# Moving the running sum of layer 2 from SBUF into a PSUM bank taken from the a groups

**Profile.** The page is one execution under the profiler, slowest core; times in us unless marked ns, Lnnn a source line. Parts: engine busy times, 40 slices in busy tenths (PEclk is TensorE's granted clock), DMA queues, the critical chain, the costliest instruction groups (busy, mean ns, idle before and its releaser), DMA issues.

```text
span 1719.8 us, 28321 instructions
## 1 busy us (share of the span) xinstructions
PE 1660.5 (97%) x7072; PEld 1317.1 (77%) x7072; DVE 1546.0 (90%) x4814; ACT 1394.2 (81%) x4571; POOL 1502.4 (87%) x1158
## 2 busy tenths in 40 slices
PE   0899999999999999999999999999999999999998
PEld 0678777877877877777777787787787778778775
DVE  1799899999999999999999999999999999999894
ACT  1688888888888888888888888888888888888894
POOL 7899999999999999999989999999999997787782
DMA  3311121112211221121221122121212112111100
GB/s 75 73 49 65 53 68 61 61 48 66 72 47 51 65 71 48 63 60 39 82 65 44 55 59 73 50 65 57 61 64 59 48 55 80 46 48 62 58 1 0
DMA packets 66943, 97.51 MB, mean 57 GB/s; under 512 B 8601, under 2 KB 25529, under 8 KB 66778
## 3 DMA queue, kind: packets, MB, share of 16 engines
q1 hardware_dynamic: 58586, 91.49, 15.5%
q0 software_dynamic: 8192, 4.21, 2.9%
HBM read 89.38 MB, written 6.30 MB: 56 GB/s over the span
## 4 chain that ended last, share of the span: by engine, by line
PE 95%; POOL 2%; ACT 1%; DVE 1%; issue 1%; DMA 0%; DVEq 0%; ACTq 0%
PE d_bank L791 14%; PE a_bank L791 13%; PE a_bank L792 13%; PE a_bank L793 13%; PE d_bank L793 13%; PE d_bank L792 13%; PE l_bank L773 6%; POOL landing L314 2%; PE l_bank L777 2%; PE l_bank L778 2%; PE l_bank L779 2%; PE l_bank L782 1%; PE a_bank L883 1%; ACT scaled L410 1%; PE a_bank L872 0%
## 5 line engine op out<-in xcount | busy, mean ns | idle before, releaser
L410 ACT ACTIVATE scaled<-a_bank,e_ring 128x128 f32<-128x128 f32 x4096 | 1165.6, 378 | 244.1 <-PE a_bank L793 236.3
L654 DVE SCALAR_TENSOR_TENSOR mixed<-d_bank,e_ring,scaled 128x128 f32<-128x128 f32 x4096 | 1123.5, 339 | 107.8 <-ACT scaled L410 105.1
L318 POOL TENSOR_TENSOR pair<-mixed 128x512 f32<-128x512 f32 x512 | 660.4, 1305 | 115.6 <-DVE mixed L654 100.8
L791 PE MATMUL a_bank<-w1h,p_hi 128*128 128x512 f32 x1024 | 452.2, 442 | 0.0
L791 PE MATMUL d_bank<-w1h,p_hi 128*128 128x512 f32 x1024 | 400.8, 391 | 4.1 <-DVE mixed L654 4.1
L792 PE MATMUL a_bank<-w1l,p_hi 128*128 128x512 f32 x1024 | 399.8, 390 | 0.0
L793 PE MATMUL a_bank<-w1h,p_lo 128*128 128x512 f32 x1024 | 399.7, 390 | 0.0
L793 PE MATMUL d_bank<-w1h,p_lo 128*128 128x512 f32 x1024 | 399.2, 390 | 0.0
L792 PE MATMUL d_bank<-w1l,p_hi 128*128 128x512 f32 x1024 | 398.8, 390 | 0.0
L318 POOL TENSOR_TENSOR a_sum<-pair 128x512 f32<-128x512 f32 x256 | 342.4, 1337 | 20.1
L314 POOL DMA_INDIRECT landing<-in_tbl,ids_all x256 | 261.1, 1020 | 47.1 <-issue 15.9
(11 more groups left out here) (126 smaller groups left out, 1078.3 us busy)
## 6 DMA issues: line engine op xcount, KB each, us to landing
xb<-x_rows SPq DMA_DIRECT2D x310, 256.0 KB
landing<-in_tbl,ids_all POOLq DMA_INDIRECT x256, 3.9
x_rows<-x_t SPq DMA_DIRECT2D x32, 128.0 KB
x_rows<-x_t SPq DMA_DIRECT2D x32, 64.0 KB
landing<-in_wt SPq DMA_DIRECT2D x1, 512.0 KB, 6.4
e_ring<-in_wt SPq DMA_DIRECT2D x1, 512.0 KB, 10.5
mixed<-in_w_pairs SPq DMA_DIRECT2D x1, 256.0 KB, 3.2
mixed<-in_w_swapped SPq DMA_DIRECT2D x1, 256.0 KB, 3.0
```

The source lines that it names most:

```text
L318: nc.gpsimd.tensor_tensor(out_, in0, in1, ALU.add).then_inc(pool_summed, 1)
L410: last = nc.scalar.activation(scaled[:, at % (2 * HALF), h * N:(h + 1) * N], a_bank[bank_no(t, at)][:, h, :], ACT.Copy, scale=e_ring[:, t ...
L654: last = nc.vector.scalar_tensor_tensor(out=mixed[:, slot, cols], in0=d_bank[bank_no(t, at)][:, h, :], scalar=e_ring[:, t % (2 * TPB), fie ...
L791: nc.tensor.matmul(o, p_hi[:, par, cols], hi, start=True, stop=False)
```

**Old kernel.**

| what | value |
|---|---|
| median of 3 runs | 1721.65 us (1721.17 to 1722.61) |
| profiled execution, its own time | 1721.8 us |
| its span in the profile | 1719.8 us |
| TensorE matmul busy | 1660.5 us (97%) |
| VectorE busy | 1546.0 us (90%) |
| ScalarE busy | 1394.2 us (81%) |
| GpSimd busy | 1502.4 us (87%) |
| chain of waits that ended last, TensorE's share | 95% |
| TensorE's granted clock in every stretch | 1.00 |
| weight loads waiting for a d bank, 200 to 1650 us | 6.8 us, 18 times, none over 0.4 us |
| the same, 1650 to 1720 us | 6.0 us, 5 times, up to 2.2 us |

**Reference program.**

```python
e = jnp.stack([tbl_0[ids[:, 0]], ..., tbl_31[ids[:, 31]]], axis=1)      # (1024, 32, 32)

def _cin_forward(inputs, filters):        # filters: (32*32, 128), (32*128, 128)
    x0 = inputs
    prev = inputs
    outs = []
    for W in filters:
        z = jnp.einsum('bhd,bmd->bhmd', x0, prev)
        b, h, m, d = z.shape
        z = z.reshape(b, h * m, d)
        cur = jnp.einsum('bpd,pn->bnd', z, W[0])
        cur = jax.nn.relu(cur)
        prev = cur
        outs.append(cur)
    result = jnp.concatenate(outs, axis=1)
    return jnp.sum(result, axis=-1)

h = jnp.concatenate([z, dense_ctx], axis=1)     # (1024, 256 + 16)
h = jnp.maximum(h @ W_top1 + b_top1, 0.0)
h = jnp.maximum(h @ W_top2 + b_top2, 0.0)
y = h @ W_top3
```

**Patch.**

`sum2` becomes a PSUM tensor of one bank. The a groups have two banks instead of three and the d groups keep three, with their turns counted apart. The last addition of each eight tiles writes into a new SBUF tensor `rows2`, from which the fold reads. The first transposes and the base of tile 1, which used the third a bank before the loop, use the bank of `sum2`; the first two a groups wait for layer-1 products that were read from their banks.

```diff
--- before.py
+++ after.py
@@ -38,7 +38,7 @@
 HG = C // N
 GROUPS = F // HG
 HALF = GROUPS // 2
-BANKS = 3
+A_BANKS, D_BANKS = 2, 3
 FIRST_BANK = 2
 PAIRS = DG * HALF
 
@@ -102,7 +102,7 @@
         a_part = sb("a_part", [P, 2, DG, N])
         sum1 = sb("sum1", [P, 2 * C])
         zeros = sb("zeros", [P, C])
-        sum2 = sb("sum2", [P, DG * N])
+        rows2 = sb("rows2", [P, DG * N])
         fold1 = sb("fold1", [P, C // 2])
         fold2 = sb("fold2", [P, DG * N // 2])
         feat1 = sb("feat1", [P, BT, P])
@@ -137,14 +137,15 @@
         wt2_sb = e_ring[:, 0:TPB, :].rearrange(flat).rearrange("p (k n) -> p k n", n=H2)
         feat1_cols = feat1[:, :, :].rearrange(flat)
 
-        d_bank = [ctx.enter_context(nc.psum_tensor(f"d_bank{i}", [P, HG, N], F32)) for i in range(BANKS)]
-        a_bank = [ctx.enter_context(nc.psum_tensor(f"a_bank{i}", [P, HG, N], F32)) for i in range(BANKS)]
+        d_bank = [ctx.enter_context(nc.psum_tensor(f"d_bank{i}", [P, HG, N], F32)) for i in range(D_BANKS)]
+        a_bank = [ctx.enter_context(nc.psum_tensor(f"a_bank{i}", [P, HG, N], F32)) for i in range(A_BANKS)]
         l1_bank = ctx.enter_context(nc.psum_tensor("l1_bank", [P, C], F32))
         x_bank = ctx.enter_context(nc.psum_tensor("x_bank", [P, C], F32))
-
-        first_turn = (a_bank[FIRST_BANK][:, :, :].rearrange(flat), l1_bank[:, :])
+        sum2 = ctx.enter_context(nc.psum_tensor("sum2", [P, DG * N], F32))
+
+        first_turn = (sum2[:, :], l1_bank[:, :])
         spread_bank = [bank_[:, :, :].rearrange(flat) for bank_ in (a_bank[0], d_bank[0], a_bank[1], d_bank[1])]
-        base1_bank = a_bank[FIRST_BANK][:, :, :].rearrange(flat)
+        base1_bank = sum2[:, :]
 
         def rolled(t, c):
 
@@ -217,8 +218,11 @@
         def group_no(t, at):
             return PAIRS * t + at
 
-        def bank_no(t, at):
-            return (group_no(t, at) + FIRST_BANK) % BANKS
+        def a_no(t, at):
+            return group_no(t, at) % A_BANKS
+
+        def d_no(t, at):
+            return (group_no(t, at) + FIRST_BANK) % D_BANKS
 
         def pool_steps(t, k):
             return POOL_OPS * t + k
@@ -408,7 +412,7 @@
                     for h in range(HG):
                         field = j * F + 2 * HG * g + h
                         last = nc.scalar.activation(scaled[:, at % (2 * HALF), h * N:(h + 1) * N],
-                                                    a_bank[bank_no(t, at)][:, h, :], ACT.Copy,
+                                                    a_bank[a_no(t, at)][:, h, :], ACT.Copy,
                                                     scale=e_ring[:, t % (2 * TPB), field:field + 1])
                     last.then_inc(a_scaled, 1)
                     if t == 0 and at in KEEP_AT[1:]:
@@ -623,14 +627,15 @@
                     nc.vector.tensor_scalar(sum2[:, :], new, 0.0, None, ALU.max).then_inc(combined, 1)
                 else:
                     wait(dve, combined, t)
-                    nc.vector.scalar_tensor_tensor(out=sum2[:, :], in0=new, scalar=0.0, in1=sum2[:, :],
+                    nc.vector.scalar_tensor_tensor(out=(rows2 if t % TPB == TPB - 1 else sum2)[:, :],
+                                                   in0=new, scalar=0.0, in1=sum2[:, :],
                                                    op0=ALU.max, op1=ALU.add).then_inc(combined, 1)
 
             def fold_layer2(b, step):
 
                 if step == 0:
                     dve.wait_ge(combined, TPB * (b + 1))
-                    nc.vector.tensor_tensor(fold2[:, :], sum2[:, 0:2 * N], sum2[:, 2 * N:4 * N],
+                    nc.vector.tensor_tensor(fold2[:, :], rows2[:, 0:2 * N], rows2[:, 2 * N:4 * N],
                                             ALU.add).then_inc(rows_folded, 1)
                 else:
                     dve.wait_ge(rows_folded, 2 * b + 1)
@@ -652,7 +657,7 @@
                         field = j * F + 2 * HG * g + HG + h
                         cols = slice(h * N, (h + 1) * N)
                         last = nc.vector.scalar_tensor_tensor(
-                            out=mixed[:, slot, cols], in0=d_bank[bank_no(t, at)][:, h, :],
+                            out=mixed[:, slot, cols], in0=d_bank[d_no(t, at)][:, h, :],
                             scalar=e_ring[:, t % (2 * TPB), field:field + 1], in1=scaled[:, slot, cols],
                             op0=ALU.mult, op1=ALU.add)
                     last.then_inc(d_added, 1)
@@ -807,16 +812,14 @@
                 for at in range(PAIRS):
                     j, g, n = at // HALF, at % HALF, group_no(t, at)
 
-                    wait(pe, a_scaled, n + 1 - BANKS)
-                    if n == 0:
-                        pe.wait_ge(base_in_sbuf, 2)
-                    if n in (1, 2):
-                        pe.wait_ge(z_ready, CHUNKS + 2 * n - 1)
-                    group(a_bank[bank_no(t, at)], j, 2 * HG * g, t % 2).then_inc(a_done, 1)
-                    wait(pe, d_added, n + 1 - BANKS)
+                    wait(pe, a_scaled, n + 1 - A_BANKS)
+                    if n in (0, 1):
+                        pe.wait_ge(z_ready, CHUNKS + 2 * n + 1)
+                    group(a_bank[a_no(t, at)], j, 2 * HG * g, t % 2).then_inc(a_done, 1)
+                    wait(pe, d_added, n + 1 - D_BANKS)
                     if n in (1, 2):
                         pe.wait_ge(z_ready, CHUNKS + 2 * n)
-                    group(d_bank[bank_no(t, at)], j, 2 * HG * g + HG, t % 2).then_inc(d_done, 1)
+                    group(d_bank[d_no(t, at)], j, 2 * HG * g + HG, t % 2).then_inc(d_done, 1)
                     if t + 1 == T and at == 1:
                         pe.wait_ge(sum1_added, T)
                         turn_features(0)
```

**Forecast.** The prediction took TensorE to bound the kernel, busy throughout the 64 tiles. Minus 5.6 us of waits, plus 1.5 us for the lost bank and plus 1 us at the start gave minus 3: 1718.6 us, range 1712 to 1726.

**Outcome.** The edit hardly moved the run time (+0.22%).

The changed kernel takes 1726.28 us (median of 12 runs, 1725.39 to 1727.17) against 1722.34 us (12 runs, 1720.95 to 1724.32) of the kernel before on the same chip: ratio 1.0022, 95% interval 1.0015 to 1.0030. It is slower by 3.9 us. The profiled executions have spans of 1724.5 and 1719.8 us, 4.7 us apart.

A forecast was written before the change was run, and what follows sets the result against it.

The forecast's parts named there:

- the gain in the 64 tiles: TensorE's weight loads before the last tiles: shorter running sums save perhaps 4 of 6.7 us of waits for d banks.
- the 27 us saved: VectorE's running sum, 56 times: 0.68 us expected instead of 1169 ns, some 27 us less, nearly all off the path.
- The loss of the third a bank: Tiles where ScalarE also copies embedding scalars or turned fields: the margin is gone, an estimated plus 1.5 us.
- the strongest way to the other side: Every tile stalls once or twice by 0.2 us on late releases, about 1735 us; slower in all: chance 0.14.
- the margin of about 0.2 us in the ordinary tile: Tightest place of an ordinary tile, ScalarE freeing two banks: about 0.2 us left before the second next a group, no stall.
- the later start: Kernel start: the first two a groups wait for one or two more layer-1 products, plus 1 us.
- The last tile: Last tile: 1.1 us saved at a 1.78 us sum ahead of a wait, with half a microsecond at the last sum.
- The 1.1 us in the tile: Last tile: saving where a 1.78 us sum stands just ahead of a 1.67 us wait of TensorE.
- The half microsecond at the last sum: Last running sum of the kernel: expected to save half a microsecond.

**Why the prediction was wrong.**

I predicted 1718.6 us, from minus 5.6 and plus 2.5 us. The measured 1726.28 us lies just above the range of 1712 to 1726 us, and the change is slower by 0.22% where I put most weight on faster or no change.

**The main cause.** Once per batch piece VectorE folds the finished sum, with both operands in SBUF. Moving the running sum to PSUM took away its contention with GpSimd at that place, so GpSimd came about 0.6 us earlier relative to VectorE (the gather 0.63 us ahead of the fold instead of 0.06 us), and the fold met GpSimd's next addition. It took 1.9 us or more at six boundaries between batch pieces, where it had taken 0.41 us at five of them and 1.48 us at the fourth. VectorE does not catch up soon there, because most of the next groups have a layer-1 operation of VectorE behind them: with it VectorE needs 1.63 us for a group, and TensorE's pair of groups takes six matmuls of 0.23 us, 1.36 us. So the weight loads waited for a d bank six times per boundary instead of twice, and the stretch from the first to the seventh fold grew by 4.56 us. With the fold changed to read one half from PSUM (and the last sum split in two for it), the kernel took 1718.67 us, ratio 0.9979, below the kernel before. With GpSimd delayed by an addition of 0.47 us and nothing else changed it took 1720.53 us, ratio 0.9989. The Trainium skill, "SBUF — State Buffer", section "Who interferes with whom", says that a VectorE instruction with two SBUF inputs contends with a GpSimd instruction that reads SBUF, and calls the port pair that they share an exclusive lock. The fold, which ends 0.28 us after the 1.30 us addition is over, agrees.

**The step that failed** is the gain in the 64 tiles, "perhaps 4 of the 6.7 us" of TensorE's waits for d banks, together with what the sum left out: it has no term for an operation of VectorE that meets GpSimd because GpSimd's place in time moves. I put these waits down to the long running sums. They did not shrink, they grew from 6.7 to 13.6 us (the table of the kernel before says 6.8). All but one of the 18 waits lie just after a boundary, where VectorE has the folds to do besides. At five of the six boundaries the sum just ahead takes 0.68 us before as after, so those ten waits were not a long sum's; at the fourth, seven waits stood behind a sum of 1.78 us and a fold of 1.48 us, and how they divide between the two is open. In ordinary tiles the 27 us saved (56 x 0.49 us, and it was saved: 687 ns instead of 1169 ns) were off the path throughout. I had looked at the total and the longest of these waits, and not at their places, and I took the fold, which the diff moves to `rows2`, to cost what it had cost.

**The loss of the third a bank** I put at 1.5 us in the tiles with more ScalarE work, and the strongest way to the other side was one or two stalls of 0.2 us in every tile, about 1735 us. The stalls didn't come. Before 1650 us the a groups wait for ScalarE once, 0.23 us, where it copies a tower weight for 1.08 us; the margin of about 0.2 us in the ordinary tile held. In the last tiles they wait four times, 2.4 us, but that took the place of waits for a d bank. With the sum put back into SBUF and only two a banks, the waits for a d bank there are 3.8 us instead of 6.0 us, and the stretch from the seventh fold to the end is 220.17 us long, against 220.00 us before. That kernel took 1723.39 us, ratio 1.0005 (0.9996 to 1.0014). So the bank and the later start together cost 0.9 us, 2.4 us at most, beside the estimated 1.2 us that its short fold at the fourth boundary gave back.

**The later start** was right: plus 1 us forecast. In the changed kernel the first a group waits 0.75 us for the layer-1 product that reads its bank and starts 12.57 us after the first transpose instead of 11.64 us (61.30 and 60.28 us on the clock of the span), and the first fold comes 1.03 us later.

**The last tile** was right in one of two parts. The 1.1 us in the tile came: the sum there takes 0.69 us instead of 1.78 us, and the stretch from the seventh fold to the end is 219.11 us with the sum in PSUM and 220.17 us with it in SBUF, both with two a banks. The half microsecond at the last sum did not: that sum took 0.68 us before and takes 0.68 us now, so there was nothing to gain. Against the kernel before, the stretch is 0.89 us shorter.

Measured in the profiles, the sum is +1.03 + 4.56 - 0.89 = +4.7 us. One number of the prediction enters none of its terms and is off: a tile takes 25.3 us, not 25.1 (1217.37 us for 48 tiles).

**What to carry to other kernels.**

When a change takes contention away between two engines, both move in time against each other, and what contends next can be another pair of operations, as here: look for every remaining operation with two SBUF operands on VectorE near a GpSimd addition, above all where VectorE has no slack. Read waits by their place in time before putting them down to an operation. In this kernel the move pays once the fold, too, reads one operand from PSUM: 1.0022 becomes 0.9979.

**What the runs showed of the hardware.**

- A fold with two SBUF operands ran in 0.41 us within GpSimd's indirect gather of 0.96 us, but took 1.9 to 2.1 us when a GpSimd addition with SBUF operands came up behind the gather, although its row starts 0.32 to 0.48 us before that of the addition. So the start of a row didn't tell which of the two went first.
- The same VectorE fold in the same place, with one operand in PSUM, took 0.41 us at every boundary.
- A wait of the weight load of up to 0.4 us cost TensorE less than that. With the fold reading one half from PSUM there were 31 waits fewer than in the changed kernel and the loop was 7.9 us shorter, 0.25 us each; with GpSimd delayed, 25 fewer and 5.9 us, 0.24 us each. That is near the 0.27 us by which VectorE's 1.63 us for a group exceed TensorE's 1.36 us for a pair.
